# Layer norm's shift on GpSimd, norm two batches ahead, and wider stores in two projection stages

### What is the reference?

```python
def _layernorm(x, axis=-1, eps=1e-05):
    m = jnp.mean(x, axis=axis, keepdims=True)
    v = jnp.var(x, axis=axis, keepdims=True)
    return (x - m) / jnp.sqrt(v + eps)
...
# L0 attention: 8 heads of 32
q = jnp.einsum('bse,pe->bsp', emb, W1).reshape(B, H, S, D)
k = jnp.einsum('bse,pe->bsp', emb, W2).reshape(B, H, S, D)
v = jnp.einsum('bse,pe->bsp', emb, W3).reshape(B, H, S, D)
q = _rope(q)
k = _rope(k)
...
# L1 attention: 16 heads of 64, 4 heads of k and v
q = (x @ Wq).reshape(B, L, H, DH)
k = (x @ Wk).reshape(B, L, KV, DH)
v = (x @ Wv).reshape(B, L, KV, DH)
...
q = q * cos + _rotate_half(q) * sin
k = k * cos + _rotate_half(k) * sin
...
x = L0_attn_emb
x = x + 0.5 * _L0_ffn_ref(_layernorm(x), ...)
x = x + _L0_attn_ref(_layernorm(x), ...)
x = x + 0.5 * _L0_ffn_ref(_layernorm(x), ...)
x = x + 0.5 * _L1_ffn_ref(_layernorm(x), ...)
x = x + _L1_attn_ref(_layernorm(x), ...)
x = x + 0.5 * _L1_ffn_ref(_layernorm(x), ...)
```

### Which lines change?

Both projections: GpSimd now also makes the shift, with two small multiplications after the power, and does so for batch b+2 while batch b is projected (in Qkv1 the norm was one batch ahead, and xn gets a second buffer there). The rounding of the turned x stands ahead of the rounding of the sums in ScalarE's list, and in Qkv1 x is turned after the second group of five and no longer after the fourth. In Qkv0 the store of a group is four transfers of 128 partitions where it was eight of 16; the stage no longer waits for its stores at its end, since the staging tiles lie where Attn0 puts nothing, and Attn0 waits for them before it loads batch 6. In Attn0 `shift` and what belongs to it stand one step later, and the two lags are 10 and 16 for 8 and 14.

```diff
-        common = {n: ctx.enter_context(nc.semaphore(n)) for n in ("consts", "x_in", "x_next", "x_rest", "out")}
+        common = {n: ctx.enter_context(nc.semaphore(n)) for n in ("consts", "x_in", "x_next", "x_rest", "out",
+                                                                       "qk0_st0", "qk0_st1", "qk0_st2", "qk0_st3",
+                                                                       "v0_st0", "v0_st1")}
...
+        def ln_shift_gpsimd(pool, S, b):
+            pool.wait_ge(S["xn"], b)
+            ln_gpsimd(pool, S, b)
+            pool.wait_ge(S["ln_rstd"], b + 1)
+            nc.gpsimd.tensor_tensor(ln_mean[:, :], ln_mv[:, :, 0], ln_rstd[:, :], ALU.mult).then_inc(S["ln_mean"], 1)
+            pool.wait_ge(S["ln_mean"], b + 1)
+            nc.gpsimd.tensor_tensor(ln_shift[:, :], ln_mean[:, :], minus[:, :], ALU.mult).then_inc(S["ln_shift"], 1)
...
+            R.at = R_ELEMS - 12288
             out = R.take(4, 4, SEQ)
...
-                for c in range(8):
-                    rows = slice(c * D0 // 2, (c + 1) * D0 // 2)
-                    sp.dma_start(qk0_d[b, kind, c].rearrange("a i t -> i a t"), A.out[rows, n % 4].bitcast(F32)
-                                 ).then_inc(S[f"st{n % 4}"], 16)
+                for a in range(4):
+                    sp.dma_start(qk0_d[b, kind, :, a].rearrange("c i t -> c (i t)"),
+                                 A.out[:, n % 4, a].bitcast(F32)).then_inc(common[f"qk0_st{n % 4}"], 16)
...
-            for i in range(4):
-                sp.wait_ge(S[f"st{i}"], 128 * NG2 // 4)
-            for i in range(2):
-                sp.wait_ge(S[f"vst{i}"], 64 * NBATCH // 2)
+                                         ).then_inc(common[f"v0_st{b % 2}"], 16)
...
-            ln_gpsimd(pool, S, 0)
-            pool.wait_ge(S["xn"], 1)
-            ln_gpsimd(pool, S, 1)
+            ln_shift_gpsimd(pool, S, 0)
+            ln_shift_gpsimd(pool, S, 1)
...
-                if n % 2 == 1 and n // 2 + 2 < NBATCH:
-                    pool.wait_ge(S["xn"], n // 2 + 2)
-                    ln_gpsimd(pool, S, n // 2 + 2)
...
+                if n % 2 == 0 and n // 2 + 2 < NBATCH:
+                    ln_shift_gpsimd(pool, S, n // 2 + 2)
...
-                act.wait_ge(S[f"st{slot}"], 128 * (n // 4))
+                act.wait_ge(common[f"qk0_st{slot}"], 64 * (n // 4))
...
-                act.wait_ge(S[f"vst{b % 2}"], 64 * (b // 2))
+                act.wait_ge(common[f"v0_st{b % 2}"], 64 * (b // 2))
...
             normalise(1)
             for n in range(NG2 + 1):
                 b, kind = divmod(n, 2)
-                if kind == 1 and b + 1 < NBATCH:
-                    xT_hi(b + 1)
                 if kind == 0 and b:
                     v_hi(b - 1)
+                if kind == 0 and b + 1 < NBATCH:
+                    xT_hi(b + 1)
                 if n:
...
+                dve.wait_ge(S["ln_shift"], b)
...
-            def shift(b):
-                dve.wait_ge(S["ln_rstd"], b + 1)
-                dve.wait_ge(S["xn"], b)
-                nc.vector.scalar_tensor_tensor(ln_shift[:, :], ln_mv[:, :, 0], -1.0, ln_rstd[:, :], ALU.mult, ALU.mult
-                                               ).then_inc(S["ln_shift"], 1)
...
-            shift(0)
...
-            shift(1)
...
-                    if b + 2 < NBATCH:
-                        shift(b + 2)
...
-        LS0, LA0 = 8, 14
+        LS0, LA0 = 10, 16
...
-            for kind in (0, 1, 2, "m", 3):
+            for kind in (0, 1, 2, 3, "m"):
...
+                if n == (NBATCH - 2) * H0:
+                    for i in range(4):
+                        sp.wait_ge(common[f"qk0_st{i}"], 64 * NG2 // 4)
+                    for i in range(2):
+                        sp.wait_ge(common[f"v0_st{i}"], 64 * NBATCH // 2)
...
-                if i == 0 and 1 <= n <= NH0:
+                if i == 1 and 1 <= n <= NH0:
                     shift(n - 1)
...
-                if i == 2 and 1 <= n <= NH0:
+                if i == 3 and 1 <= n <= NH0:
                     read_shift(n - 1)
...
-                if i == 2 and 1 <= n <= NH0:
+                if i == 3 and 1 <= n <= NH0:
                     turn_shift(n - 1)
...
-            xn = F.take(TT, D)
+            xn = F.take(2, TT, D)
...
-                if n % NGRP1 == 1 and n // NGRP1 + 1 < NBATCH:
-                    ln_gpsimd(pool, S, n // NGRP1 + 1)
...
+                if n % NGRP1 == 0 and n // NGRP1 + 2 < NBATCH:
+                    ln_shift_gpsimd(pool, S, n // NGRP1 + 2)
...
             def normalise(b):
                 act.wait_ge(S["ln_shift"], b + 1)
-                act.wait_ge(S["xT_ps"], b)
+                act.wait_ge(S["xT_ps"], max(b - 1, 0))
                 for t in range(TT):
-                    last = nc.scalar.activation(A.xn[:, t, :], x[:, b * TT + t, :], ACT.Identity,
+                    last = nc.scalar.activation(A.xn[:, b % 2, t, :], x[:, b * TT + t, :], ACT.Identity,
                                                 bias=ln_shift[:, t:t + 1], scale=ln_rstd[:, t:t + 1])
                 last.then_inc(S["xn"], 1)
...
+            normalise(1)
             for n in range(NG + 1):
                 b, c = divmod(n, NGRP1)
-                if n:
-                    hi(n - 1)
-                if c == 1 and b + 1 < NBATCH:
-                    normalise(b + 1)
-                if c == 4 and b + 1 < NBATCH:
+                if c == 2 and b + 1 < NBATCH:
                     xT_hi(b + 1)
                 if c == 0 and b:
                     v_hi(b - 1)
+                if n:
+                    hi(n - 1)
+                if c == 2 and b + 2 < NBATCH:
+                    normalise(b + 2)
...
-            def shift(b):
-                dve.wait_ge(S["ln_rstd"], b + 1)
-                dve.wait_ge(S["xn"], b)
-                nc.vector.scalar_tensor_tensor(ln_shift[:, :], ln_mv[:, :, 0], -1.0, ln_rstd[:, :], ALU.mult, ALU.mult
-                                               ).then_inc(S["ln_shift"], 1)
...
-            shift(0)
+            moments(1)
...
             for n in range(NG):
                 b, c = divmod(n, NGRP1)
+                if c == 1 and b:
+                    v_lo(b - 1)
+                if c == 2 and b + 1 < NBATCH:
+                    xT_lo(b + 1)
                 turn(n)
-                if c == 2 and b:
-                    v_lo(b - 1)
-                if b + 1 < NBATCH:
-                    if c == 0:
-                        moments(b + 1)
-                    if c == 1:
-                        shift(b + 1)
-                    if c == 4:
-                        xT_lo(b + 1)
+                if c == 0 and b + 2 < NBATCH:
+                    moments(b + 2)
...
             for b in range(NBATCH):
                 for c in range(NGRP1):
                     group(NGRP1 * b + c)
-                    if c == 3 and b + 1 < NBATCH:
+                    if c == 1 and b + 1 < NBATCH:
                         transpose_x(b + 1)
                 values(b)
...
+                nc.gpsimd.memset(minus[:, :], -1.0).then_inc(common["consts"], 1)
```

More of the change, by code:

```diff
@@ L90, in macaron @@
         half_neg = sb("half_neg", [P, TT], F32)
+        minus = sb("minus", [P, TT], F32)
         ln_stats = sb("ln_stats", [P, TT, 6], F32)
@@ L756, in macaron @@
             wo_ps = psum[:, 5, :]
-            SEMS = ("raw tables sel w_ps w_hi w_lo " + LN_SEMS + " ln_shift xT_ps xT_hi xT_lo ab_ps by_cos by_sin"
-                    " sum hi lo v_ps v_hi v_lo st0 st1 st2 st3 vst0 vst1")
+            SEMS = ("raw tables sel w_ps w_hi w_lo " + LN_SEMS + " ln_mean ln_shift xT_ps xT_hi xT_lo ab_ps by_cos by_sin"
+                    " sum hi lo v_ps v_hi v_lo")
         NG2 = 2 * NBATCH
@@ L800, in qkv0_sync @@
                                          A.v[rows, b % 2, c2].rearrange("s t j d -> s t (j d)").bitcast(F32)
-                                         ).then_inc(S[f"vst{b % 2}"], 16)
-            for i in range(4):
-                sp.wait_ge(S[f"st{i}"], 128 * NG2 // 4)
-            for i in range(2):
-                sp.wait_ge(S[f"vst{i}"], 64 * NBATCH // 2)
+                                         ).then_inc(common[f"v0_st{b % 2}"], 16)
         def qkv0_gpsimd(pool, S):
             A = Qkv0
-            ln_gpsimd(pool, S, 0)
-            pool.wait_ge(S["xn"], 1)
-            ln_gpsimd(pool, S, 1)
+            ln_shift_gpsimd(pool, S, 0)
+            ln_shift_gpsimd(pool, S, 1)
             pool.wait_ge(S["raw"], 4 * 16)
@@ L1032, in macaron @@
             on_hi, on_lo = R.take(QT0, D), R.take(QT0, D)
+            assert R.at <= R_ELEMS - 12288
             prob = F.take(NP, SEQ)
@@ L1872, in macaron @@
             v_ps = psum[:, 6:8, :].rearrange("p a (t d) -> p (a t) d", d=D)
-            SEMS = ("raw scaled raw_o tables w_hi w_lo wo1 wo2 " + LN_SEMS + " ln_shift xT_ps xT_hi xT_lo ab_ps by_cos by_sin"
+            SEMS = ("raw scaled raw_o tables w_hi w_lo wo1 wo2 " + LN_SEMS + " ln_mean ln_shift xT_ps xT_hi xT_lo ab_ps by_cos by_sin"
```

(7 more changed lines are left out.)

### Where does the old version spend its time?

How to read it: one execution, slowest core, us unless ns; L and a number is a source line. 1 busy time by engine, 2 the same in 40 slices (tenths; PEclk the granted TensorE clock), 3 DMA queues, 4 the chain that set the end, 5 groups by cost and what they waited for, 6 DMA issues and landing times. The chain is left out here.

```text
span 3160.6 us, 48980 instructions
## 1 busy us (share of the span) xinstructions
PE 2793.4 (88%) x16752; PEld 2339.8 (74%) x16752; DVE 2196.1 (69%) x4099; ACT 1791.6 (57%) x3498; POOL 1570.0 (50%) x1412
## 2 busy tenths in 40 slices
PE   7999987399997999993999677699999999996998
PEld 6888876256555898883888556577777877776888
DVE  6533357388885633358887587588888888886886
ACT  3444444277774444443554333588888888884554
POOL 3211148499994311142323478576666776662332
PEclk9999999699998999995999889799999999998999
DMA  5357428744431136522000366422222222201000
GB/s 182 137 214 293 164 66 192 187 97 91 92 89 60 44 154 242 213 68 82 1 0 1 132 237 262 157 69 70 71 71 71 71 69 71 71 27 56 13 20 21
DMA packets 275714, 334.16 MB, mean 106 GB/s; under 512 B 159014, under 2 KB 203302, under 8 KB 268582
## 3 DMA queue, kind: packets, MB, share of 16 engines
q1 hardware_dynamic: 263974, 236.10, 24.8%
q0 software_dynamic: 11520, 95.24, 8.1%
HBM read 215.51 MB, written 115.74 MB: 105 GB/s over the span
## 5 line engine op out<-in xcount | busy, mean ns | idle before, releaser
L141 PE MATMUL psum<-rounded 128*128 128x512 f32 (+3 forms) x1728 | 629.0, 364 | 117.1 <-DVE x L1674 32.7
L2210 POOL TENSOR_TENSOR plain<-plain 128x512 f32<-128x512 f32 x512 | 516.6, 1040 | 248.8 <-DVE plain L2263 248.8
L142 PE MATMUL psum<-rounded 128*128 128x512 f32 (+3 forms) x1728 | 610.0, 353 | 0.0
L143 PE MATMUL psum<-rounded 128*128 128x512 f32 (+3 forms) x1728 | 608.9, 352 | 0.0
L141 PEld LDWEIGHTS psum<-rounded 128*128 128x128 f32 (+1 forms) x1728 | 339.6, 197 | 161.9 <-issue 86.0
L555 DVE TENSOR_TENSOR rounded<-plain,rounded 128x512 fp32r<-128x512 f32 x272 | 187.8, 691 | 382.0 <-ACT rounded L372 374.5
L2226 ACT ACTIVATE plain<-psum,plain 128x512 f32<-128x512 f32 x512 | 353.8, 691 | 165.4 <-DVE plain L2253 165.0
L2253 DVE TENSOR_REDUCE plain<-psum 128x1 f32<-128x512 f32 x512 | 351.7, 687 | 133.3 <-PE psum L2304 119.7
L143 PEld LDWEIGHTS psum<-rounded 128*128 128x128 f32 (+1 forms) x1728 | 338.4, 196 | 34.7
L1361 POOL TENSOR_TENSOR plain<-plain 128x256 f32<-128x256 f32 (+1 forms) x132 | 157.9, 1212 | 404.1 <-DVE plain L1578 377.7
L142 PEld LDWEIGHTS psum<-rounded 128*128 128x128 f32 (+1 forms) x1728 | 339.8, 197 | 22.7
(11 more groups left out here) (217 smaller groups left out, 5982.9 us busy)
## 6 DMA issues: line engine op xcount, KB each, us to landing
rounded<-qk_d SPq DMA_DIRECT2D x640, 64.0 KB, 2.0
qk_d<-rounded SPq DMA_DIRECT2D x40, 1024.0 KB, 5.4
rounded<-qk_d SPq DMA_DIRECT2D x256, 128.0 KB, 2.6
qk_d<-rounded SPq DMA_DIRECT2D x128, 128.0 KB, 2.9
y_sorted<-plain SPq DMA_DIRECT2D x19, 512.0 KB, 3.8
plain<-x_sorted SPq DMA_DIRECT2D x18, 512.0 KB, 11.0
v_d<-rounded SPq DMA_DIRECT2D x32, 256.0 KB, 3.9
rounded<-v_d SPq DMA_DIRECT2D x64, 128.0 KB, 2.5
```

The lines of the kernel that those rows point to most:

```text
L141: nc.tensor.matmul(out_, w_hi, v_hi, start=start, stop=False)
L142: nc.tensor.matmul(out_, w_hi, v_lo, start=False, stop=False)
L143: return nc.tensor.matmul(out_, w_lo, v_hi, start=False, stop=stop)
L2210: nc.gpsimd.tensor_tensor(pr, pr, A.r_sum[:, at:at + 1].to_broadcast([P, SEQ]), ALU.mult).then_inc(S["norm"], 1)
```

### How long did it take before?

| | |
|---|---|
| median of three runs | 3161.0 us (3156.39 to 3164.59) |
| profiled execution | 3162.35 us, span 3160.6 us |
| busy over the span | PE 88%, PEld 74%, DVE 69%, ACT 57%, POOL 50% |
| DMA over the span | 334.16 MB |

### Faster or slower?

Faster: a run takes 0.66% less time than it did.

The kernel takes 3140.41 us (3137.89 to 3142.26) where it took 3161.94 us in the same runs: ratio 0.9934, 95% interval 0.9916 to 0.9951. It is faster, by a third of the 61 us that were forecast, and lies outside the range. The profiled execution took 3142.26 us, its span is 3140.5 us.

What follows compares the result with a forecast made beforehand. The launch was taken as a chain of stages, each adding or giving back its own microseconds (DMA engines limit the Qkv0-Attn0 boundary, GpSimd Attn0): 16 + 12 + 20 + 15 = 63 us, 3161 - 63 = 3098, taken as 3100 us, range 3072 to 3130.

Steps and rivals of the forecast that it cites:

- Four wide stores for eight narrow ones shorten the backlog, minus 16 us at the stage's end: Between Qkv0 and Attn0: four wide transfers for eight narrow ones shorten the backlog of stores; with the dropped wait, minus 16 us.
- Attn0 no longer waits for the stores, so only 8 of the 24 us of idle time stay: Qkv0-Attn0 boundary: of GpSimd's 24.36 us idle, about 8 us of barrier and first loads remain; part of the minus 16 us.
- Faster stores and the earlier rounding take 12 us out of Qkv0's batches: Qkv0's batches: faster stores remove ScalarE's 12.3 us wait, its new order the rest of VectorE's 32.0 us wait; minus 12 us.
- Attn0, minus 20 us: Attn0: one step later VectorE's maximum is there, removing GpSimd's wait ahead of the cast; 25 us less filling and a new wait.
- the 2 us allowed for a new wait: Attn0: allowance taken off the 25 us gain for a new wait; 2 us.
- The longer filling, put at 3 us: Attn0: two more steps of filling take back about 3 us of the 25 us gain.
- Qkv1, minus 15 us: Qkv1: earlier turning removes TensorE's 16.7 us wait, VectorE's list loses 12.2 us of shifts; half the sum counts, minus 15 us.
- half of the sum of 28.9 us: Qkv1: TensorE's 16.7 us and VectorE's 12.2 us overlap, both VectorE and GpSimd being near 80% busy, so half counts.
- GpSimd's extra operations as the danger: Strongest opposite case: two more GpSimd operations in each of 16 batches, about 7 us with waits; 3173 us, slower 0.03.
- the two Qkv0 steps: Qkv0: the shorter store backlog at the boundary to Attn0, minus 16 us, and fewer waits in the batches, minus 12 us.

### Why the forecast had the direction right and the size wrong

The main cause of the measured gain is Qkv1, which got 21.8 us shorter (247.3 to 225.5), with Attn0 11.3 us shorter (400.1 to 388.9). The main cause of the missing two thirds is the store of q and k in Qkv0: it was to gain and cost 12.5 us. With the old narrow stores put back into the changed kernel it took 3130.3 us instead of 3140.4. With stores just as wide as the change's, but to 128 adjoining rows of DRAM or to 16 blocks (q and k then land permuted), it took 3110.9 and 3115.6 us, inside the forecast range; even so Qkv0 gave back 16 to 18 us and not 28.

- **Four wide stores for eight narrow ones shorten the backlog, minus 16 us at the stage's end.** This step failed. The step rested on there being four transfers for eight and did not look at their DRAM side. A store of 128 partitions whose DRAM side is 8 blocks used only half of the DMA engines' time: the share was 0.52, at 193 GB/s, while only such stores were in flight. The same 128 partitions to 16 blocks had 0.96 at 306 GB/s, Attn0 began at 580.9 us instead of 611.4, and the kernel took 3115.6 us. The Trainium skill ("DMA: Bandwidth & Descriptors", section "Why a DMA increments its semaphore by 16 and not by 1") states the rule: the number of engines is the largest up to 16 that divides the slowest dimension of both access patterns. Those two runs agree with it: with 8 blocks half of the engines' time was used, with 16 blocks nearly all.
- **Attn0 no longer waits for the stores, so only 8 of the 24 us of idle time stay.** This failed too. GpSimd's idle time stayed at 23.6 us, because it was mostly not the wait that the change drops: SyncE was still issuing stores, until 595.4 us before and 610.2 us after, and the loads of Attn0 stand behind them in the same list. The profile before said so: the last four stores were issued until 595.4 us and Attn0 began at 599.2, so the dropped wait could be worth at most 3.8 us. With the narrow stores and the wait dropped it was 1.2 us from the last issue to Attn0, 2.6 less, but the issues ended 2.5 us later and Attn0 began at 599.1. Only faster stores moved the boundary: with the adjoining rows 12.5 us of idle time stayed, a gain of 12 of the 16 us.
- **Faster stores and the earlier rounding take 12 us out of Qkv0's batches.** This failed in both parts: the wait for old stores does hold the batches up, but the wide stores made it longer, and the earlier rounding brought nothing. ScalarE's wait for old stores of v doubled, 12.3 to 24.3 us, and VectorE's wait behind it went from 32.0 to 46.2 us. With the adjoining rows ScalarE's wait was 1.5 us, VectorE's 22.6 us, and the batches up to GpSimd's last operation were 6 us shorter than before the change, half of the 12. The rest of VectorE's wait, which the earlier rounding was to shorten, was 32.0 - 12.3 = 19.7 us before the change, 46.2 - 24.3 = 21.9 after it, 35.2 - 13.6 = 21.6 with the narrow stores put back and 22.6 - 1.5 = 21.1 with the adjoining rows. So the new order took nothing off it; what that rest is made of stays open. With the narrow stores the DMA engines were busy all the while (share 0.87 from 480 to 599 us), as before.
- **Attn0, minus 20 us.** The mechanism was right, the size was not. GpSimd's idle time ahead of the cast (its small operation on the row maximum), 18.3 us in 46 heads, went to zero as forecast, but 8.7 of the 9.1 us in 51 heads that are now spent ahead of the low parts are waits for ScalarE's rounded high part, about 0.17 us a head, and the cast went from 310 to 347 ns. By these rows a head gains 0.40 - 0.17 - 0.04 = 0.19 us, 12 us over 64 heads. The term that failed is the 2 us allowed for a new wait: the wait and the longer cast took (0.17 + 0.04) x 64 = 13 us. The longer filling, put at 3 us, cost about 2 (the first low part came 17.7 us after the stage's first operation before, 19.4 us after). Alone this part brought 11.6 us.
- **Qkv1, minus 15 us.** It brought 21.8 us, and alone 20.4: the term was sized too small by counting half of the sum of 28.9 us, where three quarters of it came. The run with the shift back on VectorE splits them: 14.8 us from the norm two batches ahead, the new order and the earlier turning, where TensorE's 16.7 us of waiting for the turned x vanished, and 7.0 us from the shift's leaving VectorE. That this gain is larger than forecast hides 7 us of what the other stages missed.
- **GpSimd's extra operations as the danger.** They took 200 ns each, 32 in all, 6.4 us, and did no harm that shows: in Qkv1, with the shift on GpSimd instead of VectorE, the stage was 7.0 us shorter.

Put together: the two Qkv0 steps were forecast at -16 and -12 and measured at +12.5 in one, Attn0 at -20 and measured at -11.3, Qkv1 at -15 and measured at -21.8.

### What carries over to other kernels?

Before a transfer is made wider, look at the outermost dimension of both sides, and afterwards at the DMA share while nothing but it is in flight: here 0.52 went with 8 outer blocks and 0.96 with 16. Idle time at a stage's boundary is worth only what the last transfer's wait is; time in which the queue is still being filled stays when the wait is dropped. When a wait is removed from an engine that is the limit, read how close the next engine is before the whole wait is counted.

### What did the runs show of the hardware beyond that?

A VectorE operation of 4 columns can take as long as a GpSimd operation beside it. Timeline of the kernel before in Qkv1, VectorE and GpSimd, 1859 to 1863 us:

```profile
1859.63 2.38 POOL L1947 TENSOR_TENSOR rounded<-plain,rounded 128x1024 fp32r<-128x1024 f32 x1
1860.01 2.01 DVE L2024 SCALAR_TENSOR_TENSOR ln_shift<-ln_mv,ln_rstd 128x4 f32<-128x4 f32 x1
```

Both end within 10 ns of 1862.02 us. Six of the seven shifts are like this one: each took 2.00 to 2.03 us and ended within 30 ns of the end of a GpSimd low part that had begun 0.4 us before it, while the one that began after a low part's end took 0.15 us. In Qkv0, where GpSimd had just finished the power and stood idle, the same instruction took 148 ns; here its mean is 1744 ns. So of the 12.2 us of seven shifts about 7 x 0.15 = 1 us is work, and the rest goes with standing beside a GpSimd operation. The Trainium skill ("SBUF — State Buffer", section "Who interferes with whom") says that a VectorE operation with two SBUF inputs and a GpSimd operation that reads SBUF exclude each other for a whole instruction, and the common ends agree with it. The split of Wo in the changed kernel is a second instance: each of its two instructions begins just behind the start of a GpSimd low part and takes a mean of 4450 ns where it took 2290, 4.3 us more over the two. In the rows below the GpSimd pair ends at 1863.50 us and the split 2.14 us later.

Timeline of the kernel after, 1858 to 1866 us:

```profile
1858.70 4.80 POOL L1948 TENSOR_TENSOR rounded<-plain,rounded 128x1024 fp32r<-128x1024 f32 x2
...
1861.20 4.44 DVE L2079 TENSOR_TENSOR rounded<-plain,rounded 64x2048 fp32r<-64x2048 f32 x1
```

Narrow stores have a limit of their own: eight of 16 partitions keep the DMA engines 0.87 busy at 204 GB/s, while 128 partitions move 306 to 314 GB/s at 0.96. The Trainium skill ("SBUF — State Buffer", section "Door 1: The DMA port swizzle") says that the partitions of a transfer decide how many of the 16 ports of SBUF it reaches, and that partitions 0 to 15 reach four. These rates point the same way, but no run here takes the number of partitions apart from the size of a transfer.
